# Two-layer graph network on one core: ScalarE writes a second copy of its high parts into PSUM, GpSimd takes every second low part, fold and row sums reordered

## The chip, the cores and the metric

The kernel runs on one core of a Trainium2 chip. The metric is the device time of one execution in microseconds; lower is better. Three runs of the kernel before gave 2404.99, 2405.06 and 2415.74 us, median 2405.06.

## The reference

With 10,000 nodes and 128 features, all in fp32:

```
h  = max(layernorm(x), 0)
x  = x + relu(adj @ (item_feat @ W_item.T + b_item) + h @ W_user.T + b_user)
h  = max(layernorm(x), 0)
A  = adj + I ;  deg = A.sum(axis=1) ;  d = deg ** -0.5
x  = x + (d[:, None] * A * d[None, :]) @ (h @ W.T + b)
```

`adj` is a dense 10000 x 10000 fp32 matrix (400 MB). The second layer needs rows of the first layer's result for all nodes, so a part of `adj` is read twice.

## The kernel before, in words

**Tiling.** The output rows are cut into 20 blocks of 512 (the last has 272). For each block the 10,000 columns of `adj` are walked in 40 units; a unit is a transposed piece of 256 columns for 512 rows, a tile of 128 partitions x 1024 fp32 (512 KB). Unit 39 is a short one of 16 partitions x 512. The loop variable `b` is the block, `k` the place of a unit in the block's order, `u` the unit's number and `g` = u // 2 its group.

**Precision.** A product of two fp32 matrices is made from fp32r parts: ScalarE writes the rounded value (high part, `adj_high`, `round_up`, line 426), and VectorE or GpSimd subtracts it from the raw tile (low part, `adj_low`, `take_low`, lines 614 and 330). TensorE then does high x high, high x low and low x high (lines 754 and 761), six 512-column products for a unit. A unit that is not split is native: four fp32 passes over the raw tile (`native_products`, line 745, two products in the code and four records in the trace), with no work for ScalarE and no low part. `NATIVES` says how many of the groups 18 to 8 are native in each block.

**Two passes.** In the first pass TensorE adds every unit of block b into `z1` with the item features `h_high`, `h_low`; for groups whose second-layer features are known already (g < min(b, 16)) it also adds into `z2` with `s_high`, `s_low`, which makes twelve products for a unit. The second pass reads the groups again that were not known. The first pass lasts from 37 to 1800 us, the second to the end.

**Rings and waits.** Raw tiles lie in 7 slots, filled by SyncE's DMA queue; a slot is free when its row sum and its low part (or its native products) are done. High and low parts lie in rings of 4: ScalarE may round unit n when TensorE has used the high part of n - 4 and the low part of n - 4 has been made; a low part waits until TensorE has used that of n - 4. Every engine works through its own list in the order written; an instruction that waits holds back all behind it.

**VectorE's list in a block of the first pass** (loop at lines 632 to 656): for each k the low part if the unit is its own, then the row sum `acc += raw` in PSUM (`row_sum`, line 629; for k = 0 a copy, line 626). Each row sum waits for the one before it. Behind k = 0's low part it folds the sums of the block before (`fold_sums`, line 618: first half plus ScalarE's copy of the second half). At fixed k it does the statistics of a layer norm (`ln_start`, k = 3 and, with the first residual, k = 14), shifts (`ln_shift`, k = 7 and 19, line 561), degrees (k = 10 and 16), the support's bias (k = 32) and the second-layer features (`second_features`, k = 37).

**GpSimd** takes the low parts of odd u while b < `SHARED` = 14, each only when the low part of the unit before it is done, and the powers (`power`, line 321) at k = 4, 11 and 15. **ScalarE** rounds, applies norms and at k = 3 does `take_z(b - 1)`: the relu of z1 (line 443) waits for TensorE's last product of the block before; behind it come the copy of z2 (line 449), and then the copy of half the row sums into `fold` (line 451). **TensorE** does the degree products at k = 2 (`degree_sums`, line 784) and turns r at k = 7 (`turn_r`, line 776).

Of the kernel before, what the change touches and what calls it, by code (L numbers as in the profile page):

```python
# [5 lines left out]
F32 = mybir.dt.float32  # L6
# [20 lines left out]
NATIVES = [11, 10, 8, 6, 5, 4, 2, 1, 0, 0, 0, 0, 0, 0, 0, 0, 0, 0, 0, 0]  # L27
SHARED = 14
# [120 lines left out]
SPLITS = [t for t in PLAN if t.split]  # L149
FIRST_PASS = [[t for t in PLAN if t.phase == 1 and t.b == b] for b in range(BLOCKS)]  # L150
SECOND_PASS = [[t for t in PLAN if t.phase == 2 and t.b == b] for b in range(BLOCKS)]
SUMMED = sum(t.phase == 1 for t in PLAN)


def gnn_two_layers(nc, x, adj_main, adj_edge, adj_rest, adj_corner, item_t, w_item_t, b_item4, w_user_t, b_user,
                   w_out_t, b_out4, out):
    ctx = ExitStack()
    with ctx:
# [6 lines left out]
        def sem(name):  # L165
# [40 lines left out]
        mv = {k: sb(f"mv_{k}", [P, CHUNKS, 2]) for k in "u2"}  # L206
        var = {k: sb(f"var_{k}", [P, CHUNKS]) for k in "u2"}
# [9 lines left out]
        h_banks = [ps_s, ps_d, z2, z1]  # L217
# [15 lines left out]
        lows_made = sem("lows_made")  # L233
        pool_lows = sem("pool_lows")
# [7 lines left out]
        STAGES = ("u_stats", "u_aggr", "u_var", "u_rstd", "u_shift", "u_norm", "u_turned", "u_relu", "u_added",  # L242
                  "z1_summed", "r_relu", "r_turned", "x1_made", "l2_stats", "l2_aggr", "l2_var",
# [25 lines left out]
        def high(t):  # L269
            return adj_high[t.ring][0:t.rows, 0:t.cols]  # L270

# [13 lines left out]
        def _(sp):  # L285
# [8 lines left out]
            for t in PLAN:  # L294
                if t.at < RAW:
                    sp.wait_ge(h_mm, min(2 * (PIECES + t.at - RAW) + 2, BLOCKS))
                else:
                    before = PLAN[t.at - RAW]
                    if before.phase == 1:
                        sp.wait_ge(row_sums, before.at + 1)  # L300
                    if before.split:
                        wait_low(sp, before)
                    else:
                        sp.wait_ge(natives_used, before.n + 1)
# [4 lines left out]
        def _(pool):  # L309
# [13 lines left out]
            def take_low(t):  # L323
# [3 lines left out]
                before = SPLITS[t.n - 1]  # L327
                if not before.pool:
                    pool.wait_ge(lows_made, before.m + 1)
                pool.tensor_tensor(low(t), raw(t), high(t).bitcast(F32), ALU.subtract).then_inc(pool_lows, 1)  # L330

            def degree_power(e):
                if e:
                    pool.wait_ge(S["d_made"], done(e - 1))
                power(dpow, deg1, "deg_safe", "deg_pow", e)

            for b in range(BLOCKS):
                for k, t in enumerate(FIRST_PASS[b]):
                    if k == 4:
                        power(rstd["u"], var["u"], "u_var", "u_rstd", b)  # L340
                    if b:
                        if k == 11:
                            degree_power(b - 1)
                        if k == 15:
                            power(rstd["2"], var["2"], "l2_var", "l2_rstd", b - 1)
# [3 lines left out]
            power(rstd["2"], var["2"], "l2_var", "l2_rstd", LAST)  # L349
# [30 lines left out]
        def _(act):  # L380
# [46 lines left out]

            def store_x1(e):
# [519 lines left out]
```

## Time and profile before

| | before |
|---|---|
| median of three runs | 2405.06 us |
| the profiled execution | 2403.12 us, span 2401.3 us |
| TensorE products busy | 2314.5 us (96%) |
| VectorE busy | 2185.6 us (91%) |
| ScalarE busy | 1325.1 us (55%) |
| GpSimd busy | 661.1 us (28%) |
| granted TensorE clock | 0.992 of full |
| DMA | 662.67 MB, mean 276 GB/s |

Busy time is the union of an engine's instructions. Products overlap and their ends are modelled, so the distance between their starts says more than their length. In the sections below PE is TensorE, DVE VectorE, ACT ScalarE, POOL GpSimd and SP SyncE; L629 is line 629 of the kernel.

The 20 blocks of the first pass, from one start of line 626 to the next, take 70.6, 75.5, 77.6, 78.3, 81.4, 82.4, 84.8, 85.7, 86.3, 88.4, 89.1, 91.7, 93.4, 95.8, 100.8, 102.6, 105.9, 105.8, 104.2 and 62.6 us (the first starts at 37.1 us, the last is taken to 1800).

### The profile page before, as it was taken

The page shows a single profiled execution, that of the slowest core. Times are in us where ns is not written, and L with a number is a line of the kernel's source. Part 1 is how long each engine was busy: PE and PEld are TensorE (multiplying, and loading weights), DVE is VectorE, ACT ScalarE, POOL GpSimd, SP SyncE. Part 2 cuts the span into 40 slices and gives each one's busy share as a digit, 9 for nine tenths or more (in the row PEclk, how much of TensorE's full clock was granted, in tenths as well). Part 3 has the DMA queues.
Part 4 walks back from the last instruction along what each step waited for, and adds up shares of the span by engine and source line. Part 5 has one row for each costly group of instructions (what it writes and reads, how often), then busy time and mean ns, then how long its engine had stood idle before and what let it go on. Part 6 is the DMA issues. An engine that isn't in the chain of part 4 may idle for free.

```text
span 2401.3 us, 30379 instructions
## 1 busy us (share of the span) xinstructions
PE 2314.5 (96%) x10126; PEld 1803.3 (75%) x10126; DVE 2185.6 (91%) x2480; ACT 1325.1 (55%) x1517; POOL 661.1 (28%) x351
## 2 busy tenths in 40 slices
PE   7999999989999999999999999999999999999998
PEld 5555666667777777777877778787797788888877
DVE  7899998999999988998899999898898999999998
ACT  3334444545555555555545444444457777777775
POOL 1234444554655555554510000000001000000001
PEclk8999999999999999999999999999999999999999
DMA  8888888777777777776756656565579999999997
GB/s 284 308 292 280 268 278 275 253 258 255 257 247 254 252 237 241 243 236 215 244 201 210 226 195 220 197 215 201 171 228 348 403 397 398 382 394 394 387 395 298
DMA packets 193426, 662.67 MB, mean 276 GB/s; under 512 B 22562, under 2 KB 23122, under 8 KB 193268
## 3 DMA queue, kind: packets, MB, share of 16 engines
q1 hardware_dynamic: 174944, 620.45, 73.4%
q10 hardware_dynamic: 13396, 24.27, 2.8%
q0 software_dynamic: 4928, 16.01, 1.8%
q8 instruction: 80, 1.31, 0.2%
q14 instruction: 78, 0.64, 0.1%
HBM read 641.74 MB, written 16.01 MB: 274 GB/s over the span
## 4 chain that ended last, share of the span: by engine, by line
PE 68%; DVE 16%; issue 11%; POOL 3%; DMA 2%; ACT 1%; DVEq 0%; SPq 0%; POOLq 0%; ACTq 0%
PE z L754 42%; PE z L761 22%; DVE acc L629 10%; POOL adj_low L330 2%; DVE adj_low L614 2%; PE z L745 2%; DMA adj<-in_adj_main 1%; DVE acc L626 1%; DVE fold L618 1%; PE ps_s L805 1%; PE ps_r L776 0%; DVE stats L547 0%; DMA s_high<-x_in 0%; DVE stats_u L547 0%; PE z L831 0%
## 5 line engine op out<-in xcount | busy, mean ns | idle before, releaser
L426 ACT ACTIVATE adj_high<-adj 128x1024 fp32r<-128x1024 f32 (+1 forms) x1138 | 1161.4, 1028 | 948.1 <-PE z L754 595.5
L614 DVE TENSOR_TENSOR adj_low<-adj,adj_high 128x1024 fp32r<-128x1024 f32 (+3 forms) x919 | 1082.1, 1187 | 80.7 <-ACT adj_high L426 54.3
L629 DVE TENSOR_TENSOR acc<-acc,adj 128x1024 f32<-128x1024 f32 (+1 forms) x780 | 926.7, 1188 | 27.6 <-DVE acc L629 0.9
L754 PE MATMUL z<-adj_high,h_high 128*128 128x512 f32 (+1 forms) x1692 | 685.4, 406 | 0.0
L330 POOL TENSOR_TENSOR adj_low<-adj,adj_high 128x1024 fp32r<-128x1024 f32 x219 | 527.2, 2407 | 534.5 <-DVE adj_low L614 404.2
L754 PE MATMUL z<-adj_high,h_low 128*128 128x512 f32 (+1 forms) x1692 | 650.0, 385 | 0.0
L761 PE MATMUL z<-adj_low,h_high 128*128 128x512 f32 (+1 forms) x1692 | 529.2, 392 | 63.6 <-POOL adj_low L330 34.6
L754 PE MATMUL z<-adj_high,s_high 128*128 128x512 f32 (+1 forms) x1280 | 496.4, 389 | 1.9 <-ACT adj_high L426 1.9
L754 PE MATMUL z<-adj_high,s_low 128*128 128x512 f32 (+1 forms) x1280 | 492.9, 386 | 0.0
L761 PEld LDWEIGHTS z<-adj_low,h_high 128*128 128x128 f32 x1692 | 306.6, 188 | 165.0 <-POOL adj_low L330 59.5
L761 PE MATMUL z<-adj_low,s_high 128*128 128x512 f32 (+1 forms) x1280 | 390.6, 386 | 0.7 <-DVE adj_low L614 0.3
L754 PEld LDWEIGHTS z<-adj_high,h_high 128*128 128x128 f32 x1692 | 318.9, 188 | 89.8 <-issue 26.4
L754 PEld LDWEIGHTS z<-adj_high,h_low 128*128 128x128 f32 x1692 | 318.9, 188 | 68.2 <-issue 12.0
L754 PEld LDWEIGHTS z<-adj_high,s_high 128*128 128x128 f32 x1280 | 241.5, 189 | 56.3 <-issue 5.8
L761 PEld LDWEIGHTS z<-adj_low,s_high 128*128 128x128 f32 x1280 | 238.8, 189 | 51.9 <-DVE adj_low L614 3.9
L754 PEld LDWEIGHTS z<-adj_high,s_low 128*128 128x128 f32 x1280 | 241.7, 189 | 47.6
L321 POOL TENSOR_TENSOR rstd_u<-var_u,minus_half 128x4 f32<-128x4 f32 x20 | 25.2, 1259 | 427.0 <-DVE var_u L556 425.6
L745 PE MATMUL z<-adj,s_high 128*128 128x512 f32 x200 | 92.7, 606 | 7.4 <-DMA s_high<-x 7.4
L618 DVE TENSOR_TENSOR fold<-acc,fold 128x512 f32<-128x512 f32 (+1 forms) x20 | 13.6, 679 | 81.6 <-ACT fold L451 81.6
L745 PE MATMUL z<-adj,s_low 128*128 128x512 f32 x176 | 79.4, 593 | 0.8 <-ACT r_t L443 0.8
L321 POOL TENSOR_TENSOR dpow<-deg,minus_half 128x4 f32<-128x4 f32 x20 | 36.9, 1844 | 140.5 <-DVE deg L571 140.5
L745 PEld LDWEIGHTS z<-adj,s_high 128*128 128x128 f32 x200 | 38.5, 194 | 48.0 <-issue 46.4
(89 smaller groups left out, 800.5 us busy)
## 6 DMA issues: line engine op xcount, KB each, us to landing
adj<-in_adj_main SPq DMA_DIRECT2D x1146, 512.0 KB, 4.7
adj<-in_adj_rest SPq DMA_DIRECT2D x46, 272.0 KB, 3.0
x_in<-in_x ACTq DMA_DIRECT2D x40, 256.0 KB, 4.2
adj<-in_item_t SPq DMA_DIRECT2D x10, 512.0 KB, 7.2
x_dram<-x ACTq DMA_DIRECT2D x20, 256.0 KB, 3.7
out_dram<-normed POOLq DMA_DIRECT2D x19, 256.0 KB, 5.0
part_dram<-part ACTq DMA_DIRECT2D x18, 256.0 KB, 2.0
x<-x_dram POOLq DMA_DIRECT2D x10, 256.0 KB, 6.3
```

The source lines that it names most:

```text
L321: pool.tensor_tensor(dst[:, :], src[:, :], minus_half[:, :], ALU.pow).then_inc(S[signal], 1)
L330: pool.tensor_tensor(low(t), raw(t), high(t).bitcast(F32), ALU.subtract).then_inc(pool_lows, 1)
L426: act.activation(high(t), raw(t), ACT.Copy).then_inc(highs_made, 1)
L614: dve.tensor_tensor(low(t), raw(t), high(t).bitcast(F32), ALU.subtract).then_inc(lows_made, 1)
L618: dve.tensor_tensor(fold[:, 0:width(e)], acc[:, 0:width(e)], fold[:, 0:width(e)], ALU.add).then_inc(S["fold_made"], 1)
L626: dve.tensor_copy(acc[:, 0:t.cols], raw(t)).then_inc(row_sums, 1)
L629: dve.tensor_tensor(acc[0:t.rows, 0:t.cols], acc[0:t.rows, 0:t.cols], raw(t), ALU.add).then_inc(row_sums, 1)
L745: last = pe.matmul(z[:, 0:w], chunk(whole_of(t.g), j % CHUNKS)[0:t.rows, :], raw(t)[:, i * w:(i + 1) * w], start=starts and i == 0, stop=e ...
L754: last = pe.matmul(z[:, 0:w], chunk(features[k], first + i)[0:t.rows, :], high(t)[:, i * w:(i + 1) * w], start=starts and i == 0 and k == ...
L761: last = pe.matmul(z[:, 0:w], chunk(features[0], first + i)[0:t.rows, :], low(t)[:, i * w:(i + 1) * w], start=False, stop=ends and i == le ...
L805: last = pe.matmul(ps_s[0:rows, c * F:(c + 1) * F], turned[:, c * P:c * P + rows], wo[:, :], start=True, stop=True)
```

## The change

The PSUM tensors `ps_s` and `ps_d` (512 columns each) go, and `ps_high` (1024 columns) takes their place; the support and degree products share `ps_r` with the turned r, with waits for that. For each low part that VectorE makes in the first pass ScalarE writes, right behind the rounding, a second copy of the high part into `ps_high` (`copy_up`), after VectorE's low part before has been made; VectorE subtracts from there. GpSimd takes odd units in all 20 blocks (`SHARED` = 20) and no longer waits for the low part of the unit before; it also makes the shifts and `d_sb`, for which VectorE writes `minus`. The low parts of the first three units of a block (those of VectorE) come before the fold. ScalarE's copy of half the sums moves ahead of `take_z`. Row sums that are not each led by a VectorE low part, with the next one also led by one, are done in two halves of 512 columns, and `row_sums` counts by 2 for a unit. `NATIVES` falls by one group in block 1 and by one in block 7.

```diff
-NATIVES = [11, 10, 8, 6, 5, 4, 2, 1, 0, 0, 0, 0, 0, 0, 0, 0, 0, 0, 0, 0]
-SHARED = 14
+AHEAD = 3
+LAG = 0
+NATIVES = [11, 9, 8, 6, 5, 4, 2, 0, 0, 0, 0, 0, 0, 0, 0, 0, 0, 0, 0, 0]
+SHARED = 20
...
+def halved():
+
+    out = set()
+    for units in FIRST_PASS:
+        low_first = [k >= AHEAD and by_vector(t) for k, t in enumerate(units)] + [True]
+        for k in range(1, UNITS):
+            if len(units[k].parts) == 2 and not (low_first[k] and low_first[k + 1]):
+                out.add(units[k].at)
+    return out
...
-        z1, z2, ps_t, ps_r, ps_s, ps_d = (bank(n) for n in ("z1", "z2", "ps_t", "ps_r", "ps_s", "ps_d"))
+        z1, z2, ps_t, ps_r = (bank(n) for n in ("z1", "z2", "ps_t", "ps_r"))
         acc = bank("acc", UNIT)
+        ps_high = bank("ps_high", UNIT)
...
                 if t.n >= RING:
                     pool.wait_ge(lows_used, t.n - RING + 1)
-                before = SPLITS[t.n - 1]
-                if not before.pool:
-                    pool.wait_ge(lows_made, before.m + 1)
                 pool.tensor_tensor(low(t), raw(t), high(t).bitcast(F32), ALU.subtract).then_inc(pool_lows, 1)
 
+            def shifts(key, prefix, k):
+                power(rstd[key], var[key], prefix + "_var", prefix + "_rstd", k)
+                pool.wait_ge(S[prefix + "_minus"], done(k))
+                pool.wait_ge(S[prefix + "_rstd"], done(k))
+                pool.tensor_tensor(shift[key][:, :], minus[key][:, :], rstd[key][:, :], ALU.mult).then_inc(
+                    S[prefix + "_shift"], 1)
...
+            def copy_up(t):
+
+                if t.m:
+                    act.wait_ge(lows_made, t.m)
+                elif t.phase == 1:
+                    act.wait_ge(h_sum, BLOCKS)
+                act.activation(high_in_psum(t).bitcast(F32R), raw(t), ACT.Copy).then_inc(psum_highs, 1)
...
+            def half_of_sums(e):
+                act.wait_ge(row_sums, 2 * UNITS * (e + 1))
+                if e:
+                    act.wait_ge(S["deg_mm"], done(e - 1))
+                act.activation(fold[:, 0:width(e)], acc[:, width(e):2 * width(e)], ACT.Copy).then_inc(S["acc_half"], 1)
...
                     if k == 3 and b:
+                        half_of_sums(b - 1)
                         take_z(b - 1)
...
                     if t.split:
                         round_up(t)
+                    if t.at >= LAG and by_vector(PLAN[t.at - LAG]):
+                        copy_up(PLAN[t.at - LAG])
...
             def take_low(t):
-                dve.wait_ge(highs_made, t.n + 1)
+                if t.phase == 1:
+                    dve.wait_ge(psum_highs, t.m + 1)
+                    known_high = high_in_psum(t)
+                else:
+                    dve.wait_ge(highs_made, t.n + 1)
+                    known_high = high(t).bitcast(F32)
                 if t.n >= RING:
                     dve.wait_ge(lows_used, t.n - RING + 1)
-                dve.tensor_tensor(low(t), raw(t), high(t).bitcast(F32), ALU.subtract).then_inc(lows_made, 1)
+                dve.tensor_tensor(low(t), raw(t), known_high, ALU.subtract).then_inc(lows_made, 1)
...
-                    dve.tensor_copy(acc[:, 0:t.cols], raw(t)).then_inc(row_sums, 1)
-                else:
-                    dve.wait_ge(row_sums, t.at)
-                    dve.tensor_tensor(acc[0:t.rows, 0:t.cols], acc[0:t.rows, 0:t.cols], raw(t), ALU.add).then_inc(
-                        row_sums, 1)
+                    dve.tensor_copy(acc[:, 0:t.cols], raw(t)).then_inc(row_sums, 2)
+                    return
+                if t.at in HALVED:
+                    for i in range(2):
+                        at = slice(i * width(t.b), (i + 1) * width(t.b))
+                        dve.wait_ge(row_sums, 2 * t.at - 1 + i)
+                        dve.tensor_tensor(acc[:, at], acc[:, at], raw(t)[:, at], ALU.add).then_inc(row_sums, 1)
+                    return
+                dve.wait_ge(row_sums, 2 * t.at)
+                dve.tensor_tensor(acc[0:t.rows, 0:t.cols], acc[0:t.rows, 0:t.cols], raw(t), ALU.add).then_inc(
+                    row_sums, 2)
...
-                    if k == 7:
-                        ln_shift("u", "u", b)
                     if b:
-                        if k == 10:
+                        if k == 6:
                             degrees(b - 1)
                         if k == 14:
                             first_residual(b - 1)
-                        if k == 16:
-                            scales(b - 1)
-                        if k == 19:
-                            ln_shift("2", "l2", b - 1)
...
-                    if t.split and not t.pool:
+                    if k == 0:
+                        for ahead in FIRST_PASS[b][:AHEAD]:
+                            if by_vector(ahead):
+                                take_low(ahead)
+                        if b:
+                            fold_sums(b - 1)
+                    if by_vector(t) and k >= AHEAD:
                         take_low(t)
-                    if k == 0 and b:
-                        fold_sums(b - 1)
                     row_sum(t, k)
...
-                        if k == 2:
+                        if k == 4:
                             degree_sums(b - 1)
-                        if k == 7:
+                        if k == 9:
                             turn_r(b - 1)
```

Counted in the kernels: in the first pass VectorE makes 487 low parts before and 375 after (20 of each the short unit 39), GpSimd 219 and 335.

## Rows read from the trace of the kernel before

**Rows 1.** Windows: blocks 4, 10, 13 and 16, and a stretch of the second pass.

```profile
core 0: us, PE busy (x) PEld busy (x) DVE busy (x) ACT busy (x) POOL busy (x), PEclk, DMA share, GB/s
...
339.10:420.50 81.40, 76.99 (x296) 53.43 (x295) 74.21 (x87) 38.50 (x49) 38.26 (x17) 0.98 0.80 265
...
848.10:937.20 89.10, 87.44 (x389) 69.79 (x388) 81.91 (x93) 49.42 (x59) 50.44 (x22) 1.00 0.72 243
...
1122.30:1218.10 95.80, 94.66 (x425) 76.67 (x423) 83.78 (x93) 49.32 (x59) 48.04 (x21) 1.00 0.69 226
...
1421.50:1527.40 105.90, 103.81 (x461) 84.77 (x459) 96.97 (x112) 49.53 (x59) 5.71 (x3) 0.98 0.60 204
...
1860.00:2260.00 400.00, 399.59 (x1762) 324.73 (x1761) 363.15 (x344) 305.09 (x292) 16.39 (x30) 1.00 1.01 394
```

**Rows 2.** Timeline of TensorE: start, length, then instruction (x is how many merged).

```profile
1000.23 0.39 PE L754 MATMUL z<-adj_high,h_high 128*128 128x512 f32 x1
1000.46 0.40 PE L754 MATMUL z<-adj_high,h_low 128*128 128x512 f32 x1
...
122.12 2.31 PE L745 MATMUL z<-adj,s_low 128*128 128x512 f32 x5
...
340.39 0.95 PE L784 MATMUL ps_d<-ones_col,fold 128*128 128x1 f32 x8
```

**Rows 3.** Timeline of VectorE in block 4: whole units, then the short unit.

```profile
395.67 1.22 DVE L614 TENSOR_TENSOR adj_low<-adj,adj_high 128x1024 fp32r<-128x1024 f32 x1
396.80 2.56 DVE L629 TENSOR_TENSOR acc<-acc,adj 128x1024 f32<-128x1024 f32 x2
...
410.67 0.68 DVE L629 TENSOR_TENSOR acc<-acc,adj 16x512 f32<-16x512 f32 x1
411.27 1.20 DVE L614 TENSOR_TENSOR adj_low<-adj,adj_high 128x1024 fp32r<-128x1024 f32 x1
```

**Rows 4.** Timeline at the start of block 5, VectorE and then ScalarE.

```profile
412.40 2.55 DVE L629 TENSOR_TENSOR acc<-acc,adj 128x1024 f32<-128x1024 f32 x2
419.75 0.69 DVE L618 TENSOR_TENSOR fold<-acc,fold 128x512 f32<-128x512 f32 x1 [4.80 <-ACT fold L451]
420.55 1.23 DVE L626 COPY acc<-adj 128x1024 f32<-128x1024 f32 x1
...
412.61 1.06 ACT L426 ACTIVATE adj_high<-adj 128x1024 fp32r<-128x1024 f32 x1 [0.92 <-DMA adj<-in_adj_main]
417.25 0.69 ACT L443 ACTIVATE r_t<-z,bu 128x512 f32<-128x512 f32 x1 [3.58 <-PE z L761]
...
419.71 2.95 ACT L426 ACTIVATE adj_high<-adj 128x1024 fp32r<-128x1024 f32 x3
```

**Rows 5.** Waits over the whole span: us in total, times, longest.

```profile
POOL adj_low L330 <- DVE adj_low L614: 404.2, 138, 12.1
...
DVE fold L618 <- ACT fold L451: 81.6, 20, 6.6
...
DVE adj_low L614 <- ACT adj_high L426: 54.3, 67, 4.8
```

**Rows 6.** Groups by shape: count, then busy us, mean ns of one.

```profile
L561 DVE SCALAR_TENSOR_TENSOR shift_u<-mv_u,rstd_u 128x4 f32<-128x4 f32 x20 | 21.0, 1050 | 0.0
...
L593 DVE TENSOR_TENSOR normed<-ps_s,bo_all 128x512 f32<-128x512 f32 x19 | 13.0, 682 | 0.0
...
L451 ACT ACTIVATE fold<-acc 128x512 f32<-128x512 f32 x19 | 11.3, 592 | 0.0
...
L602 DVE TENSOR_TENSOR s_low<-normed,s_high 128x512 fp32r<-128x512 f32 x16 | 10.8, 678 | 0.0
...
L418 ACT ACTIVATE s_high<-normed 128x512 fp32r<-128x512 f32 x16 | 10.1, 633 | 0.5
...
L556 DVE TENSOR_SCALAR var_u<-mv_u 128x4 f32<-128x4 f32 x20 | 4.1, 206 | 0.7
```

**Rows 7.** The tile adj_low: ns shortest/median/longest, first and last start.

```profile
L614 DVE TENSOR_TENSOR adj_low<-adj,adj_high x919: 423/1221/1937, 44.1 to 2390.9; 128x1024 fp32r<-128x1024 f32 x165, 16x512 fp32r<-16x512 f32 x10, 128x544 fp32r<-128x544 f32 x8, 16x272 fp32r<-16x272 f32 x1
L330 POOL TENSOR_TENSOR adj_low<-adj,adj_high x219: 2358/2403/3576, 45.5 to 1208.9; 128x1024 fp32r<-128x1024 f32 x110
```

More of the change, by code:

```diff
@@ L149, with by_vector @@
 SPLITS = [t for t in PLAN if t.split]
+def by_vector(t):
+    return t.split and not t.pool
+def halved():
[6 more added lines that the diff above has]
+    return out
 FIRST_PASS = [[t for t in PLAN if t.phase == 1 and t.b == b] for b in range(BLOCKS)]
@@ L270, in high, with high_in_psum @@
             return adj_high[t.ring][0:t.rows, 0:t.cols]
+        def high_in_psum(t):
+            return ps_high[0:t.rows, 0:t.cols]
         def low(t):
@@ L339, in _ @@
                     if k == 4:
-                        power(rstd["u"], var["u"], "u_var", "u_rstd", b)
+                        shifts("u", "u", b)
                     if b:
@@ L344, in _ @@
                         if k == 15:
[L345 removed]
+                            shifts("2", "l2", b - 1)
                     if t.pool:
@@ L348, in _ @@
             degree_power(LAST)
-            power(rstd["2"], var["2"], "l2_var", "l2_rstd", LAST)
+            shifts("2", "l2", LAST)
             pool.wait_ge(S["fold_made"], done(LAST))
@@ L592, in support_bias @@
                 for rows, lo, hi in spans(e):
-                    last = dve.tensor_tensor(normed[0:rows, lo:hi], ps_s[0:rows, lo:hi], bo_all[0:rows, lo:hi], ALU.add)
+                    last = dve.tensor_tensor(normed[0:rows, lo:hi], ps_r[0:rows, lo:hi], bo_all[0:rows, lo:hi], ALU.add)
                 last.then_inc(S["sup_bias"], 1)
@@ L781, in degree_sums @@
                 if e:
-                    pe.wait_ge(S["deg_safe"], done(e - 1))
+                    pe.wait_ge(S["sup_bias"], done(e - 1))
                 for c, rows in chunks(e):
-                    last = pe.matmul(ps_d[0:rows, c:c + 1], fold[:, c * P:c * P + rows], ones_col[:, :],
+                    last = pe.matmul(ps_r[0:rows, c:c + 1], fold[:, c * P:c * P + rows], ones_col[:, :],
                                      start=True, stop=True)
@@ L801, in support @@
                 pe.wait_ge(S["h2_relu"], done(e))
-                if e:
-                    pe.wait_ge(S["sup_bias"], done(e - 1))
+                pe.wait_ge(S["x1_made"], done(e))
                 for c, rows in chunks(e):
-                    last = pe.matmul(ps_s[0:rows, c * F:(c + 1) * F], turned[:, c * P:c * P + rows], wo[:, :],
+                    last = pe.matmul(ps_r[0:rows, c * F:(c + 1) * F], turned[:, c * P:c * P + rows], wo[:, :],
                                      start=True, stop=True)
```

56 lines of the change are left out of this document (26 added, 30 removed).

## The prediction

> **What bounds the kernel now.** I read the windows first, cut at the block starts (the VectorE copy of line 626) and ending with a stretch of the second pass [rows 1]. The reader should see three regimes. In the second pass the DMA share is 1.01 at 394 GB/s: that stretch is at the limit of its transfers, the change leaves its work alone, and it moves in time as a whole. In the blocks of the first pass (37 to 1800 us) the DMA share is 0.80 and less, so the limit is an engine. Next the spacing of starts, not the durations, because instructions overlap. TensorE starts a 512-column product every 0.23 us; five records of a native product take 2.31 us, so (2.31 - 0.59)/4 = 0.43 us each; a set of eight short ones takes 0.95 us [rows 2]. The second pass confirms the rate: 1762 products in 400 us are 0.227 us each [rows 1]. VectorE goes from a low part to a row sum in 1.13 us, but from a row sum to the next row sum in 2.56 - 1.23 = 1.33 us, since the second waits for the first to finish; a 512-column instruction leaves after 0.60 us [rows 3].
>
> With these I make two demands for each block. TensorE, a unit: native 4 x 0.43 = 1.72 us, first pass alone 6 x 0.227 = 1.36, both passes 12 x 0.227 = 2.72; besides them some 4.0 us per block of short products (16 at about 0.11, twelve transposes at no more, and the user product, 0.86). Block 4 has 10 native, 8 double and 22 single units, one of them half size: 17.2 + 21.8 + 29.2 + 4.0 = 72.2 us, where it took 81.4 [rows 1]. Block 16: 32 double, 8 single, 101.4 us of 105.9. Block 13: 93.2 of 95.8. Summed over 20 blocks TensorE wants 1642 us of 1763: 121 us is the most that any cure of its waits can give.
>
> VectorE in block 4: 15 whole low parts and one short, 17.6 us; 40 row sums, 39 x 1.13 + 0.6 = 44.7; 24 of them follow a row sum directly, 24 x 0.20 = 4.8; fold 0.8 with 4.8 us of idling ahead of it; the rest, 8.7 us, are statistics, shifts and features. That is all of the 81.4 us: blocks 0 to 8 are bound by VectorE, including a stall at the block's start. That stall is seen at 415 us: the last row sums end at 414.96, ScalarE starts the relu at 417.25 because it waits for TensorE, and VectorE folds only at 419.75 [rows 4]. It sums to 81.6 us over 20 blocks [rows 5]. From block 9 on TensorE's demand is the larger.
>
> **The change, part by part.**
>
> The copy in PSUM. For every low part that VectorE keeps in the first pass (375 after; 487 before) ScalarE runs one more 128x1024 copy. Three of its copies take 2.95 us, so (2.95 - 1.06)/2 = 0.95 us each [rows 4]. No row shows a copy from SBUF to PSUM: the nearest are 512-column ones, SBUF to SBUF 633 ns and PSUM to SBUF 592 ns [rows 6], so I bound it between 0.90 and 1.00 us and take 0.95. A pair of units (one low part for VectorE, one for GpSimd) then costs ScalarE 3 x 0.95 = 2.85 us, against VectorE's 1.13 + 4 x 0.60 = 3.54. In blocks of 89 us it had 49.4 us busy [rows 1]; 20 more copies make 68. It fits, but it is in order: the copy for the next low part waits for the last one, for there is one buffer, and the rounding of the following units stands behind that wait, and TensorE waits for those. VectorE does two row sums (2.4 us) between two low parts, so the copy hides while ScalarE is no more than 1.3 us late. Its jobs between units are of one or two microseconds (from the relu to the next rounding, three copies, 2.46 us [rows 4]) and mostly fit in that and the 0.7 us that it gains per pair. I charge 1 us per block, between 0 and 4.
>
> VectorE's own subtraction. Its operand in PSUM costs nothing: 512 columns take 682 ns from PSUM and SBUF, 678 ns from SBUF alone [rows 6]. The Trainium skill speaks against this: VectorE: DVE Perf Modes, section on the TRN2 errata, gives 120 cycles of fixed cost for a PSUM source and 58 for an SBUF source. By it each of the 375 would cost 65 ns more, 24 us in all; by the rows 4 ns, 1.5 us. The sum goes by the rows.
>
> GpSimd. The low part of line 330 has a median of 2403 ns and a longest of 3576, VectorE's 1221 and 1937 [rows 7]: now and then one waits for the other. The order written out by hand keeps this rare and costs GpSimd 404.2 us of waiting [rows 5], which bounds nothing while it idles. With one operand in PSUM that meeting ends; two or three of a block's low parts lengthened by a part of 1937 - 1221 = 716 ns are some 0.3 us per block off VectorE. The Trainium skill (SBUF — State Buffer, section SBUF: two separate sides) says that a VectorE instruction with two SBUF inputs and a GpSimd instruction exclude each other for the whole instruction; the excess of 1173 ns on the longest, about one VectorE low part, agrees. By that rule only the features' instructions (k = 37) still collide. I charge 0.5 us per block for them, between 0 and 2.4, one GpSimd instruction.
>
> In blocks 14 to 19 GpSimd takes 19 of 40 low parts each: VectorE loses 19 x 1.13 = 21.5 us per block and gets far under TensorE (78 against 101). GpSimd has 19 x 2.4 = 46 us of work in 106. TensorE's demand stays, so all that can come back is its own waiting there: 105.9 - 101.4 = 4.5 us in block 16. Block 13, which already shares, waits 2.6 us; with the start mended I take 2.0.
>
> Fold. The copy of half the sums moves ahead of the relu and no longer waits for TensorE, and VectorE has two low parts to do first. At 415 us the rounded unit 2 is there from 413.67 [rows 4], so low part 2 would fill 1.1 us and the fold follow at 416 instead of 419.75. The 4.1 us per block (81.6/20) go, and up to 1.1 us come back where copy 2 waits for low part 0. The degree products move from k = 2 to 4 and VectorE's reading of them from k = 10 to 6: VectorE may stop there until TensorE is at unit 4. By then it has done some 12 us since the last row sum, and TensorE's four units take 5.4 to 6.9, so I cost that at nothing; if TensorE is 4 us late, it costs those.
>
> Halved row sums. Nearly all are cut: 39 x (1.20 - 1.13) = 2.7 us added, the 24 x 0.20 = 4.8 of block 4 gone: 2.1 us less. In fully split blocks (20 x 0.20 = 4.0 against 2.7) 1.3 us less.
>
> Small steps. A shift takes 1050 ns on VectorE though a like-sized one-input instruction takes 206 [rows 6]: it too meets GpSimd, and I price the second norm's like it.  Both go to GpSimd; two negations at about 0.1 us come. That is 1.5 us off VectorE per block. GpSimd's small product shows in no row: between 0.1 us and the 2.4 of its largest; ScalarE needs it some seven units later, so nothing is charged. Two groups less are native: TensorE's demand falls by 0.7 us in blocks 1 and 7, VectorE does two low parts more in all.
>
> **The sum.** Block 4, VectorE: 81.4 - 4.8 - 2.1 - 1.5 - 0.3 = 72.7 us, TensorE 72.2. Where both are that close they hold each other up; blocks 13 and 16 stand 2.6 and 4.5 us above demand, and I take 3.5 including the charges for copy and collision: 76, 5.4 less than before. The same sums for blocks 0 to 8 give 3.0, 4.5, 5.1, 3.8, 5.4, 4.9, 5.6, 4.4 and 3.7: 40 us. Blocks 9 to 13 come to TensorE's demand plus 2: 4.1, 2.1, 2.0, 1.0 and 0.7: 10 us. Blocks 14 to 19: 2.9, 1.9, 2.5, 2.4, 1.0 and 3.0: 14 us. Together 64 us. The profiled execution took 2403.1 us around a span of 2401.3, the median of the runs 2405.1, 2 us more: 2405 - 64 = 2341 us.
>
> **The rivals.** (a) The hold-ups eat the gain. If coupling costs 7 us per block instead of 3.5 in blocks 0 to 8 and TensorE's waits in the later blocks come mostly from latency (one more copy in the chain ring slot, rounding, copy, low part), some 30 us remain: 2375. For it: that chain is 1 us longer; VectorE already waits for high parts. Against: that is 54.3 us over 919 low parts [rows 5], so most are ready early. (b) ScalarE becomes the pacemaker, slower than before. If it is late by more than 1.3 us as a rule, each pair costs VectorE 1.1 us more (4.6 for 3.5). All 135 whole low parts of blocks 0 to 8 would lose 148 us against the 40 won, 2405 + 108 - 24 (later blocks) = 2490; from about 60 of the 135 on the change is a loss. A pair's 2.85 us against 3.54 speaks against it. (c) Nearly nothing changes: only the start's stall moves to the next wait, and TensorE stands as long as before: within 12 us of 2405. (d) The waits go almost wholly; 95 us of the 121: 2310.
>
> **How the numbers follow.** Forecast (gain of 45 to 85 us) 0.55; (a) 0.20; (d) 0.08; (c) 0.07; (b) 0.10. The range reaches over (a) and to (d)'s edge, leaving out (b), (c) and the far side of (d): 2305 to 2388. About 0.5% (12 us) is what a measurement of this kernel can tell from no change: faster 0.83, same 0.07, slower 0.10.
>
> **What would show it.** Right: no idling ahead of the fold beyond 1 us; row sums of 512 columns 0.60 us apart; VectorE's low parts at 1.22 us with no 1.9 among them; 335 low parts on GpSimd near 2.4; block 4 near 76 us, block 16 near 103. Wrong: VectorE waiting for the new ScalarE copy by more than 4 us per block, ScalarE's copies to PSUM over 1.1 us, VectorE stopping at the degrees for TensorE, GpSimd's low parts named as what TensorE waits for in blocks 14 to 19. The second pass must keep its length of about 601 us.

## The result, and the profile after

The changed kernel takes 2320.56 us (median of four runs, 2317.99 to 2324.44) against 2405.96 us for the kernel before (median of four, the three above and one of 2406.86): 0.9638 of its time, 95% interval 0.9607 to 0.9668. Forecast were 2341 us and a gain of 64; 85 came. The profiled execution is the longest of the four (2324.4 us, span 2322.6) and stands 78.7 us under that of before.

The windows again, cut at the starts of the blocks; these answer to [rows 1]: blocks 4, 10, 13 and 16, and then the whole second pass.

```profile
core 0: us, PE busy (x) PEld busy (x) DVE busy (x) ACT busy (x) POOL busy (x), PEclk, DMA share, GB/s
...
327.20:401.20 74.00, 73.12 (x295) 52.46 (x294) 71.73 (x124) 51.67 (x63) 37.10 (x20) 1.00 0.84 288
...
801.10:886.60 85.50, 85.50 (x388) 70.16 (x387) 78.03 (x128) 66.95 (x80) 49.21 (x25) 1.00 0.77 253
...
1065.80:1159.40 93.60, 93.60 (x424) 76.88 (x424) 79.97 (x128) 67.22 (x80) 49.23 (x25) 1.00 0.68 231
...
1355.00:1456.80 101.80, 101.80 (x461) 83.67 (x460) 79.39 (x128) 67.57 (x80) 49.20 (x25) 1.00 0.64 212
...
1718.00:2322.00 604.00, 593.85 (x2629) 477.87 (x2627) 537.06 (x552) 445.25 (x442) 38.76 (x67) 1.00 0.98 380
```

The first column is the block's length. The reader should see that in blocks 10, 13 and 16 TensorE is busy without a gap (85.50 of 85.50), and that the granted clock is 1.00 where blocks 4 and 16 had 0.98. Over all 20 blocks the times are 71.8, 71.6, 72.0, 72.7, 74.0, 75.6, 78.9, 81.7, 80.6, 83.1, 85.5, 88.2, 91.0, 93.6, 96.4, 99.2, 101.8, 101.9, 100.5 and 59.8 us (the last is taken to 1719). Against the demands: blocks 8 to 17 take TensorE's demand plus 0.4 to 1 us, blocks 1 to 7 between 1 and 4 us more than the larger of the two demands. Blocks 0 to 8 gave 44 us (40 forecast), 9 to 13 gave 17 (10), 14 to 19 gave 22 (14). Two us of these 83 went into a later start of block 0 (39.1 for 37.1) and two into the second pass.

The timeline at the start of block 5, VectorE and then ScalarE, answers to [rows 4].

```profile
396.82 2.49 DVE L681 TENSOR_TENSOR acc<-acc,adj 128x512 f32<-128x512 f32 x4
399.21 1.21 DVE L663 TENSOR_TENSOR adj_low<-adj,ps_high 128x1024 fp32r<-128x1024 f32 x1
400.34 0.69 DVE L667 TENSOR_TENSOR fold<-acc,fold 128x512 f32<-128x512 f32 x1
401.16 1.23 DVE L675 COPY acc<-adj 128x1024 f32<-128x1024 f32 x1
...
399.34 0.60 ACT L481 ACTIVATE fold<-acc 128x512 f32<-128x512 f32 x1 [0.85 <-DVE acc L681]
399.96 0.69 ACT L490 ACTIVATE r_t<-z,bu 128x512 f32<-128x512 f32 x1
401.33 0.60 ACT L496 ACTIVATE part<-z 128x512 f32<-128x512 f32 x1 [0.69 <-PE z L810]
```

The copy of half the sums runs under a low part, and VectorE goes from there to the fold with no idling; before, it stood for 4.80 us. Four half row sums take 2.49 us, (2.49 - 0.69)/3 = 0.60 us apart.

The waits over the whole span answer to [rows 5].

```profile
POOL adj_low L355 <- ACT adj_high L459: 728.8, 286, 11.0
ACT adj_high L459 <- PE z L803: 201.9, 317, 2.6
DVE adj_low L663 <- ACT ps_high L467: 185.6, 151, 4.0
...
ACT ps_high L467 <- DVE adj_low L663: 98.9, 80, 2.7
```

The fold is gone from this list. GpSimd waits more than before, but for high parts. The new wait is VectorE's for ScalarE's copy, 185.6 us; only 27.3 of them lie before 640 us, in blocks 0 to 7, where VectorE still counts.

What TensorE gains by it stands in the third number behind the count, its idle time ahead of the products with a low part, before and after: 63.6 us fall to 5.4.

```profile
L761 PE MATMUL z<-adj_low,h_high 128*128 128x512 f32 (+1 forms) x1692 | 529.2, 392 | 63.6 <-POOL adj_low L330 34.6
...
L810 PE MATMUL z<-adj_low,h_high 128*128 128x512 f32 (+2 forms) x1700 | 520.9, 386 | 5.4 <-POOL adj_low L355 2.5
```

The tile adj_low (ns shortest/median/longest) answers to [rows 7]; the first row is the second pass, the second the first pass.

```profile
L663 DVE TENSOR_TENSOR adj_low<-adj,adj_high x432: 422/1224/1228, 1715.5 to 2312.2; 128x1024 fp32r<-128x1024 f32 x135, 16x512 fp32r<-16x512 f32 x7, 128x544 fp32r<-128x544 f32 x2
L663 DVE TENSOR_TENSOR adj_low<-adj,ps_high x375: 416/1211/1223, 46.2 to 1713.5; 128x1024 fp32r<-128x1024 f32 x166, 16x512 fp32r<-16x512 f32 x11, 128x544 fp32r<-128x544 f32 x11
L355 POOL TENSOR_TENSOR adj_low<-adj,adj_high x335: 1355/2407/2436, 46.6 to 1714.1; 128x1024 fp32r<-128x1024 f32 x158, 128x544 fp32r<-128x544 f32 x10
```

No low part of the first pass is lengthened any more: the longest are 1223 and 2436 ns, where they were 1937 and 3576.

### The profile page after: what moved, and what is told of

Read it like the earlier page. It is cut to its first block, busy times and chain, and to the rows that moved or that the text cites. A ratio compares the mean times of both kernels' runs of the same rounds, so it can differ in the third digit from the quotient of the medians.

```text
span 2322.6 us, 32032 instructions
## 1 busy us (share of the span) xinstructions
PE 2285.9 (98%) x10134; PEld 1806.6 (78%) x10134; DVE 2045.3 (88%) x3088; ACT 1639.6 (71%) x1896; POOL 892.5 (38%) x527
## 4 chain that ended last, share of the span: by engine, by line
PE 83%; DVE 7%; issue 5%; DMA 3%; ACT 1%; POOL 1%; ACTq 0%; DVEq 0%; POOLq 0%; SPq 0%
PE z L803 51%; PE z L810 25%; PE z L794 4%; DVE acc L681 3%; DMA adj<-in_adj_main 2%; DVE adj_low L663 2%; PE ps_r L852 1%; PE z L878 1%; PE ps_r L825 1%; PE ps_t L820 1%; POOL adj_low L355 1%; PE ps_r L833 1%; ACT ps_high L467 0%; DMA s_high<-x 0%; ACT adj_high L459 0%
## 5 line engine op out<-in xcount | busy, mean ns | idle before, releaser
L459 ACT ACTIVATE adj_high<-adj 128x1024 fp32r<-128x1024 f32 (+1 forms) x1142 | 1156.6, 1024 | 525.1 <-PE z L803 201.9
L355 POOL TENSOR_TENSOR adj_low<-adj,adj_high 128x1024 fp32r<-128x1024 f32 (+1 forms) x335 | 785.3, 2346 | 731.1 <-ACT adj_high L459 728.8
L681 DVE TENSOR_TENSOR acc<-acc,adj 128x512 f32<-128x512 f32 (+1 forms) x1480 | 899.1, 676 | 2.4 <-issue 0.2
L803 PE MATMUL z<-adj_high,h_high 128*128 128x512 f32 (+2 forms) x1700 | 689.8, 407 | 1.9 <-ACT r_t L490 1.9
L803 PE MATMUL z<-adj_high,h_low 128*128 128x512 f32 (+2 forms) x1700 | 651.8, 384 | 0.0
L663 DVE TENSOR_TENSOR adj_low<-adj,ps_high 128x1024 fp32r<-128x1024 f32 (+2 forms) x375 | 434.3, 1158 | 186.0 <-ACT ps_high L467 185.6
L663 DVE TENSOR_TENSOR adj_low<-adj,adj_high 128x1024 fp32r<-128x1024 f32 (+2 forms) x432 | 504.1, 1188 | 59.6 <-ACT adj_high L459 37.6
L810 PE MATMUL z<-adj_low,h_high 128*128 128x512 f32 (+2 forms) x1700 | 520.9, 386 | 5.4 <-POOL adj_low L355 2.5
L467 ACT ACTIVATE ps_high<-adj 128x1024 fp32r<-128x1024 f32 (+2 forms) x375 | 363.4, 969 | 99.7 <-DVE adj_low L663 98.9
L803 PEld LDWEIGHTS z<-adj_high,h_high 128*128 128x128 f32 (+1 forms) x1700 | 319.4, 188 | 93.6 <-issue 26.3
L803 PEld LDWEIGHTS z<-adj_high,h_low 128*128 128x128 f32 (+1 forms) x1700 | 319.6, 188 | 69.1 <-issue 13.6
```

The costliest lines, as they stand in the source:

```text
L459: act.activation(high(t), raw(t), ACT.Copy).then_inc(highs_made, 1)
L467: act.activation(high_in_psum(t).bitcast(F32R), raw(t), ACT.Copy).then_inc(psum_highs, 1)
L663: dve.tensor_tensor(low(t), raw(t), known_high, ALU.subtract).then_inc(lows_made, 1)
L681: dve.tensor_tensor(acc[:, at], acc[:, at], raw(t)[:, at], ALU.add).then_inc(row_sums, 1)
L803: last = pe.matmul(z[:, 0:w], chunk(features[k], first + i)[0:t.rows, :], high(t)[:, i * w:(i + 1) * w], start=starts and i == 0 and k == ...
L810: last = pe.matmul(z[:, 0:w], chunk(features[0], first + i)[0:t.rows, :], low(t)[:, i * w:(i + 1) * w], start=False, stop=ends and i == le ...
```

## The experiments

Ratios are to runs of the kernel before on the same chip; the changed kernel's is 0.9638. Times of different groups are compared by these ratios.

### The start of the block alone, and undone

To the kernel before, with `half_of_sums` taken out of `take_z` as in the change:

```diff
                     if k == 3 and b:
+                        half_of_sums(b - 1)
                         take_z(b - 1)
...
+                    if k == 0:
+                        for ahead in FIRST_PASS[b][:3]:
+                            if ahead.split and not ahead.pool:
+                                take_low(ahead)
+                        if b:
+                            fold_sums(b - 1)
-                    if t.split and not t.pool:
+                    if t.split and not t.pool and k >= 3:
                         take_low(t)
-                    if k == 0 and b:
-                        fold_sums(b - 1)
```

> The kernel before with one part added: the low parts of the first three units ahead of the fold, and half the sums copied ahead of the relu. Theory: the 4 us of each start go; blocks 0 to 8 gain 3 to 4 us each and the later ones 1 to 1.5: 35 to 55 us less, ratio 0.977 to 0.985. Rival (the stall only moves): under 15 us, ratio over 0.994.

Measured: 2351.99 us, 0.9767 (0.9753 to 0.9782), some 56 us less, a little more than forecast: the start alone is two thirds of the gain. Undone in the changed kernel:

```diff
-AHEAD = 3
+AHEAD = 1
...
-                        half_of_sums(b - 1)
                         take_z(b - 1)
...
                     act.activation(part[:, 0:width(e)], z2[:, 0:width(e)], ACT.Copy).then_inc(S["part_made"], 1)
+                half_of_sums(e)
```

> The changed kernel with the block's start as before: only the low part of unit 0 comes ahead of the fold, and ScalarE copies half the sums behind the relu and the copy of z2. Theory: VectorE idles some 4 us at each start again; in blocks 1 to 8 most of that is lost, and in the later ones the low parts after the start come late and TensorE waits about 1 us: 30 to 50 us above the changed kernel, ratio to the kernel before 0.976 to 0.985. Rival (with the low parts shared in all blocks VectorE catches up): within 10 us of the changed kernel, ratio under 0.968.

Measured: 2358.47 us, 0.9798 (0.9778 to 0.9819), about 38 us over the changed kernel. The wait is back as it was, 82.9 us:

```profile
DVE fold L666 <- ACT fold L481: 82.9, 20, 7.2
```

### GpSimd's share, alone, with the start, and undone

To the kernel before:

```diff
-SHARED = 14
+SHARED = 20
```

> The kernel before with one part added: GpSimd takes every second low part in all 20 blocks, in the fixed order. Theory of the prediction (blocks 14 to 19 have only TensorE's own waiting of 3 to 5 us each to give, and some of it remains): 8 to 18 us less than before, ratio 0.9925 to 0.9967. Rival (GpSimd's 2.4 us make the low parts late): no gain or a loss.

Measured: 2389.18 us, 0.9922 (0.9907 to 0.9937), 19 us less. The start and the share together:

> The kernel before with two parts added: the block's start reordered, and GpSimd sharing in all blocks. Alone they gave ratios of 0.9767 and 0.9922. Theory (both remove the same waits of TensorE in blocks 14 to 19, so they overlap there): together 0.974 to 0.976. Rival (they add up): 0.969.

Measured: 2353.0 us, 0.9764 (0.9749 to 0.9779): no different from the start alone. Block 16 shows why. The windows of that block in three kernels (share alone, start alone, both):

```profile
1417.20:1519.60 102.40, 102.17 (x461) 83.65 (x460) 83.63 (x93) 49.36 (x59) 50.44 (x22) 1.00 0.66 211
```

```profile
1381.10:1483.00 101.90, 101.90 (x461) 83.75 (x460) 97.29 (x112) 49.32 (x58) 5.71 (x3) 1.00 0.65 212
```

```profile
1384.80:1487.00 102.20, 102.20 (x462) 83.98 (x461) 82.69 (x93) 49.31 (x58) 50.47 (x22) 1.00 0.67 211
```

Each of the two brings the block to within 1 us of TensorE's demand (101.4) by itself, from 105.9; with the start alone VectorE is busy 97.29 of 101.90 us and still does not hold it up. They remove the same 4 us. In the changed kernel it is otherwise:

```diff
-SHARED = 20
+SHARED = 14
```

> The changed kernel with GpSimd taking low parts in blocks 0 to 13 only. In blocks 14 to 18 VectorE then has one row sum (1.13 us) between two low parts to hide the copy (0.95 us and a wait on either side), so a unit takes about 2.35 us, 40 of them and 8 us of the rest make 102 us against TensorE's 96 to 101. Theory: blocks 14 to 18 lose 3 to 6 us each against the changed kernel: 2335 to 2350. Rival (ScalarE with 80 copies a block in order becomes the pacemaker): 15 us and more per block, over 2390.

Measured: 2356.36 us, 0.9777 (0.976 to 0.9793), 33 us more, above my range and far from the rival's. Blocks 14 to 18 take 104.5, 105.2, 105.2, 104.5 and 103.3 us, 3 to 8 us more each, and block 19 some 6 more. The timeline of VectorE and then ScalarE, from the first units of block 17:

```profile
1479.49 1.21 DVE L663 TENSOR_TENSOR adj_low<-adj,ps_high 128x1024 fp32r<-128x1024 f32 x1
1480.62 1.22 DVE L684 TENSOR_TENSOR acc<-acc,adj 128x1024 f32<-128x1024 f32 x1
1481.80 1.22 DVE L663 TENSOR_TENSOR adj_low<-adj,ps_high 128x1024 fp32r<-128x1024 f32 x1
...
1480.74 1.03 ACT L467 ACTIVATE ps_high<-adj 128x1024 fp32r<-128x1024 f32 x1 [3.40 <-DVE adj_low L663]
1481.70 1.04 ACT L459 ACTIVATE adj_high<-adj 128x1024 fp32r<-128x1024 f32 x1
1483.06 1.03 ACT L467 ACTIVATE ps_high<-adj 128x1024 fp32r<-128x1024 f32 x1 [0.31 <-DVE adj_low L663]
```

With one row sum between two low parts the single buffer sets the pace: low part 1.21, copy 1.03, their hand-overs, 2.31 us a unit (1479.49 to 1481.80) against 2.26 without waits. That is 2 us over 40 units. More is lost where no row sum stands between two low parts, ahead of the fold: VectorE waits 1.09 us for the copy twice there (1470.03 and 1472.35), the relu stands behind these copies in ScalarE's list, and TensorE waits 3.0 us for it. Over block 16 VectorE is busy 98.51 us and waits 6.2 for the copy, 104.7 of 105.20 us: it holds the block up. So the share is worth nothing beside the new start, and 33 us once the copy in PSUM is there: the copy is what makes it necessary.

### The copy in PSUM undone, with and without the order

VectorE reads `high(t)` in SBUF, `copy_up` is not called.

```diff
-                if t.phase == 1:
-                    dve.wait_ge(psum_highs, t.m + 1)
-                    known_high = high_in_psum(t)
-                else:
-                    dve.wait_ge(highs_made, t.n + 1)
-                    known_high = high(t).bitcast(F32)
+                dve.wait_ge(highs_made, t.n + 1)
+                known_high = high(t).bitcast(F32)
...
-                    if t.at >= LAG and by_vector(PLAN[t.at - LAG]):
-                        copy_up(PLAN[t.at - LAG])
-            for t in PLAN[SUMMED - LAG:SUMMED]:
-                if by_vector(t):
-                    copy_up(t)
```

> The changed kernel with one part undone: VectorE subtracts the high part that lies in SBUF, ScalarE makes no second copy; GpSimd still works without a fixed order. Theory (the meeting of VectorE's two-input low parts with GpSimd's matters): VectorE's low parts go from 1.21 us to lengths of up to 3.6, some 15 us more per fully split block on VectorE, which costs time in blocks 1 to 8 (VectorE-bound) and little from block 9 on; 2380 to 2410 us. Rival (what counted was only the rigid order and the block's start): low parts stay near 1.22 us, ScalarE is relieved of 375 copies, and the time is that of the changed kernel or less, 2310 to 2325.

Measured: 2385.94 us, 0.9902 (0.9887 to 0.9918), 64 us over the changed kernel, though ScalarE has 375 copies less. 45 of them lie in blocks 0 to 8 and 19 in blocks 9 to 13, where I had expected little. The tile adj_low, and then the group of VectorE's whole low parts, say where they go:

```profile
L654 DVE TENSOR_TENSOR adj_low<-adj,adj_high x807: 420/1225/3450, 45.4 to 2376.0; 128x1024 fp32r<-128x1024 f32 x151, 128x544 fp32r<-128x544 f32 x6, 16x512 fp32r<-16x512 f32 x5
L355 POOL TENSOR_TENSOR adj_low<-adj,adj_high x335: 1350/2406/4702, 46.7 to 1777.3; 128x1024 fp32r<-128x1024 f32 x158, 128x544 fp32r<-128x544 f32 x10
```

```profile
L654 DVE TENSOR_TENSOR adj_low<-adj,adj_high 128x1024 fp32r<-128x1024 f32 x740 | 1059.1, 1440 | 131.6 <-ACT adj_high L459 104.9 <-PE z L801 0.2
```

The mean whole low part over both passes is 1440 ns, (1440 - 1224) x 740 = 160 us of lengthening, and all of it falls on the first pass, since in the second these take 1223 ns; the longest took 3450 ns, a low part and nearly a whole one of GpSimd. Then with the fixed order of before added back:

```diff
                     pool.wait_ge(lows_used, t.n - RING + 1)
+                before = SPLITS[t.n - 1]
+                if not before.pool:
+                    pool.wait_ge(lows_made, before.m + 1)
```

> As the one before, but GpSimd again waits for the low part of the unit ahead of its own, as in the kernel before. Theory: the order avoids most of the meetings, so VectorE's low parts are near 1.25 us, GpSimd's work is delayed by one VectorE low part, and what the copy in PSUM buys over this order is small: 2325 to 2345. Rival (the copy in PSUM carries the gain): 2370 to 2400.

Measured: 2334.96 us, 0.9692 (0.9675 to 0.971), 13 us over the changed kernel. The order does not end the meetings, as I had expected of it: the mean whole low part is 1306 ns, and the longest are 2943 on VectorE and 3622 on GpSimd. It cuts the 160 us of lengthening to (1306 - 1224) x 740 = 61. So of the 64 us, 51 are got back by three lines with a wait, and the copy in PSUM, the part that the change is named after, is worth 13 us.

### Whole row sums, and the native groups of before

To the changed kernel:

```diff
-HALVED = halved()
+HALVED = set()
```

> The changed kernel with whole row sums. Each row sum that follows another waits 0.20 us longer, and the halves' 0.07 us are saved: 1.3 to 2.5 us more per block on VectorE. Theory: that shows only in blocks 1 to 8, 8 to 16 us in all: 2329 to 2337. Rival (it is hidden, or halving is worth more because it frees raw tiles earlier): within 4 us of the changed kernel, or 20 us and more above.

Measured: 2334.03 us, 0.9685 (0.9671 to 0.97), 11 us more, 9 of them in blocks 2 to 9. And the native groups:

```diff
-NATIVES = [11, 9, 8, 6, 5, 4, 2, 0, 0, 0, 0, 0, 0, 0, 0, 0, 0, 0, 0, 0]
+NATIVES = [11, 10, 8, 6, 5, 4, 2, 1, 0, 0, 0, 0, 0, 0, 0, 0, 0, 0, 0, 0]
```

> The changed kernel with the native groups of the kernel before (10 in block 1, 1 in block 7). By the demands VectorE loses 1.1 us in each of the two blocks and TensorE gains 0.7: VectorE was the larger by 0.9 and 1.1 us, so the two blocks should be 0 to 2 us shorter together; ratio 0.962 to 0.964. Rival (TensorE is what holds them): 1.4 us longer.

Measured: 2321.08 us, 0.9641 (0.9625 to 0.9657): no difference. Block 7 takes 81.8 us with one native group and 81.7 with none.

### Two copies

```diff
-                act.activation(high_in_psum(t).bitcast(F32R), raw(t), ACT.Copy).then_inc(psum_highs, 1)
+                act.activation(high_in_psum(t).bitcast(F32R), raw(t), ACT.Copy).then_inc(first_copies, 1)
+                act.wait_ge(first_copies, t.m + 1)
+                act.activation(high_in_psum(t).bitcast(F32R), raw(t), ACT.Copy).then_inc(psum_highs, 1)
```

> The changed kernel with each copy into PSUM made twice, one after the other, so that ScalarE is about 1.1 us later for every VectorE low part of the first pass (rival b of the prediction: ScalarE as pacemaker). A pair of units then costs ScalarE some 4.0 us against VectorE's 3.5. Theory: blocks 5 to 8 lose 0.5 us a pair, 5 to 10 us each, blocks 9 to 11 a little, and from block 12 on TensorE's demand hides it: 25 to 50 us above the changed kernel, ratio 0.974 to 0.985. Rival (latency of the chain counts in all blocks): 90 us and more above, ratio over 1.0.

Measured: 2409.97 us, 0.9998 (0.9989 to 1.0008), 87 us over the changed kernel: near the rival's number, above mine. The timeline in block 10, VectorE and then ScalarE, and the windows of blocks 8 and 16:

```profile
907.05 1.22 DVE L666 TENSOR_TENSOR adj_low<-adj,ps_high 128x1024 fp32r<-128x1024 f32 x1 [0.28 <-ACT ps_high L470]
...
910.95 1.22 DVE L666 TENSOR_TENSOR adj_low<-adj,ps_high 128x1024 fp32r<-128x1024 f32 x1 [0.28 <-ACT ps_high L470]
...
904.95 1.01 ACT L468 ACTIVATE ps_high<-adj 128x1024 fp32r<-128x1024 f32 x1
905.99 1.03 ACT L470 ACTIVATE ps_high<-adj 128x1024 fp32r<-128x1024 f32 x1
906.95 1.99 ACT L460 ACTIVATE adj_high<-adj 128x1024 fp32r<-128x1024 f32 x2
```

```profile
673.50:765.40 91.90, 86.45 (x365) 66.88 (x364) 78.44 (x129) 86.03 (x100) 49.27 (x25) 0.96 0.74 235
1435.00:1538.20 103.20, 102.17 (x461) 83.64 (x460) 79.44 (x129) 87.04 (x100) 49.28 (x25) 1.00 0.65 209
```

A pair takes 3.90 us, as expected, but ScalarE's other jobs come on top: 20 x 3.90 = 78, and 92 to 93 us are measured for each of blocks 7 to 11. I had compared pairs alone and left out the rest: ScalarE is busy 86.03 of the 91.90 us of block 8, so 8 us are other jobs and 6 us are waits, most of them (4.7) for the low part before. The clock is 0.96 in that block, but TensorE's demand with it, some 83 us, stays under 91.9. Against the changed kernel blocks 6 to 9 lost 9 to 11 us each, blocks 10 to 13 4 to 7, and from block 14 on it was 1 or 2. So the mechanism was the theory's (a pacemaker where TensorE's demand is lower), not latency in all blocks; its size was the rival's. It also tells how far the changed kernel is from it: ScalarE is busy 66.33 us in block 8 there, against 80.6 us that the block takes.

### Two attempts at a faster kernel

ScalarE's relu first, then the half, then the copy of z2:

```diff
-                        half_of_sums(b - 1)
                         take_z(b - 1)
...
                     S["r_relu"], 1)
+                half_of_sums(e)
```

> The changed kernel with ScalarE's relu ahead of the copy of half the sums, and that copy ahead of the copy of z2: a half-way order. Theory (in early blocks TensorE waits 1.5 to 2.5 us for the relu, because the half waits for VectorE's last row sum; in late blocks the half would again wait for TensorE, where VectorE has time to spare): 0 to 8 us less than the changed kernel, ratio 0.960 to 0.964. Rival (the half must come first, that was the gain): 10 to 20 us more.

Measured: 2321.41 us, 0.963 (0.9616 to 0.9645): the same. The fold waits for the half 6.6 us in all here (12 times, 1.5 at most), against 81.6 in the kernel before, though the half is queued behind the relu again. So the gain of the start does not hang on the half being ahead of the relu. It lies in the low parts ahead of the fold, or in the half being ahead of the copy of z2, which waits for TensorE's last product too; the two were not tried apart. More low parts to GpSimd:

```diff
-pool = split and phase == 1 and b < SHARED and u % 2 == 1 and u < UNITS - 1
+pool = split and phase == 1 and b < SHARED and (u % 2 == 1 or 1 <= b < 8 and u % 8 == 4) and u < UNITS - 1
...
-NATIVES = [11, 9, 8, 6, 5, 4, 2, 0, 0, 0, 0, 0, 0, 0, 0, 0, 0, 0, 0, 0]
+NATIVES = [11, 8, 7, 5, 4, 3, 1, 0, 0, 0, 0, 0, 0, 0, 0, 0, 0, 0, 0, 0]
```

> The changed kernel with GpSimd taking also the even units 4, 12, 20, 28 and 36 in blocks 1 to 7, where VectorE still holds the blocks up, and one native group less in blocks 1 to 6. By the demands VectorE falls to 65.5 to 72.5 us in these blocks and TensorE to 66.2 to 76.9, GpSimd has up to 60 us of work. Theory: these seven blocks come to TensorE's demand plus 1 to 2 us: 12 to 20 us less than the changed kernel, ratio 0.955 to 0.959. Rival (two GpSimd low parts in a row, 4.8 us, are what TensorE then waits for): no gain, ratio 0.963 and above.

Measured: 2329.22 us, 0.9663 (0.9647 to 0.9679): no gain, and some 6 us slower, though the two intervals overlap. Block 4 takes 79.3 us for 74.0. The blocks are cut at VectorE's copy, and TensorE enters block 4 late: 317 products fall into it instead of 295. It was held up at the end of block 3: TensorE, VectorE and GpSimd, then windows around it.

```profile
313.97 0.39 PE L803 MATMUL z<-adj_high,h_low 16*128 16x512 f32 x1
317.75 0.79 PE L810 MATMUL z<-adj_low,h_high 16*128 16x512 f32 x1 [3.39 <-DVE adj_low L663]
...
319.49 0.63 PE L803 MATMUL z<-adj_high,h_high 128*128 128x512 f32 x1
319.92 0.63 PE L803 MATMUL z<-adj_high,h_low 128*128 128x512 f32 x1
...
313.88 3.21 DVE L649 SCALAR_TENSOR_TENSOR x<-normed,d_sb,x 128x128 f32<-128x128 f32 x4
317.03 0.67 DVE L663 TENSOR_TENSOR adj_low<-adj,ps_high 16x512 fp32r<-16x512 f32 x1
...
313.92 2.50 POOL L355 TENSOR_TENSOR adj_low<-adj,adj_high 128x1024 fp32r<-128x1024 f32 x1 [6.90 <-ACT adj_high L459]
```

```profile
317.00:324.50 7.50, 6.75 (x15) 5.02 (x16) 7.16 (x11) 3.52 (x4) 2.39 (x1) 0.54 0.67 226
324.50:331.00 6.50, 6.50 (x23) 4.02 (x22) 4.66 (x16) 4.20 (x6) 1.77 (x1) 1.00 0.37 117
```

The features' four instructions have two inputs in SBUF and meet a GpSimd low part: 3.21 us instead of the 1.13 that they took in the kernel before at 409 us. The low part behind them is late, TensorE stands for 3.39 us, and then its clock is granted at half. Other blocks came out from 2.3 us shorter to 0.6 longer than in the changed kernel; that VectorE's lower demand bought nothing in block 7 (82.2 us) I can't explain: low parts of both engines and the relu each hold TensorE up there for 0.7 to 1.6 us. No kernel tried beats the changed one.

## Why the prediction was right, and where its sizes were off

**What bounds it.** The 121 us ceiling held: blocks 8 to 17 sit 0.4 to 1 us above the worked-out demand. Saying which engine bounds which block was right for 1 to 7 and for 9 on. Block 0 gained nothing (71.8 us for 70.6); ScalarE waits there for raw tiles, 35.8 us in all.

**The fold.** Right, and its share was undersized: it was charged as VectorE's idling in blocks 0 to 8 and as "2.6 goes to 2.0" later. Alone it gives 56 us. The term that failed is the 2.0 us kept above TensorE's demand in blocks 9 to 19: 0.4 to 1 stayed, some 15 us over these blocks. That is the whole distance between the forecast's 64 us and the 78.7 between the profiled executions (4 us more in blocks 0 to 8 and 4 less at the two ends cancel); the other 7 us up to the 85 of the medians lie in the profiled executions, the changed one being the longest of its four and that of before shorter than all of its four. In that term lay the low parts behind the fold: in the kernel before TensorE waited 2.1 us for one in block 16, and that wait cost more than its length, as the last section shows; in the changed kernel no wait for a low part is left in that block.

**GpSimd's share.** "VectorE gets far under TensorE" in blocks 14 to 19 was true (79.39 of 101.80) and beside the point: it gives nothing once the start is mended. Its worth, 33 us, is that it undoes a cost of the copy, one that the prediction saw for pairs (two row sums to hide a copy) and not for the case without sharing.

**The copy in PSUM.** ScalarE's copies leave at 0.95 us, as taken; their mean length is 1014 ns against 1056 into SBUF. VectorE's low parts from PSUM take 1211 ns at the median, 1224 from SBUF. The fixed cost of 62 cycles more that the Trainium skill (VectorE: DVE Perf Modes, the TRN2 errata) gives for a PSUM source, by estimate 65 ns, is not there: the rows decided rightly. The rule of the Trainium skill (SBUF — State Buffer, section SBUF: two separate sides) that a VectorE instruction with two SBUF inputs and a GpSimd instruction exclude each other agrees with 3450 and 4702 ns in the kernel with high parts in SBUF and no order, and with 1223 and 2436 with the copy in PSUM. The charge for VectorE waiting on the copy, 1 us per block, was 1.7 us in block 4 and 3.8 in block 7: low by 1 to 3. In block 16 the wait is 22.0 us. The prediction had named more than 4 us per block as a sign of being wrong; it is none there, because VectorE is busy only 79.39 of 101.80 us and TensorE waits for no low part. The charge for collisions in the features, 0.5, was near: the four take 370 ns each in the mean where they had 424, but the low part of the features (`s_low`), two inputs in SBUF as well, takes 1141 where it had 678.

**Small steps.** By their own numbers (two shifts at 1.05, less two negations at 0.1) they come to 1.9 us per block, not the 1.5 of the sum; over blocks 0 to 8 that is under 4 us.

**Halved row sums.** 1.3 to 2.1 us per block were forecast for VectorE; 11 us in all were measured by undoing them. **Native groups:** nothing, as the demands said. **Rivals.** (a) and (d) lay on either side. The gain of 85 us is at the upper edge of the forecast's own case, and the time is nearer to (d)'s 2310 than to 2341: from block 8 on TensorE's waits did go almost wholly, as (d) has it. (b) is real, one copy away: with two copies per low part the whole gain is gone. That point is passed by 3.9 against 3.5 us a pair plus ScalarE's other jobs and waits, not by the 1.1 us per pair that the rival charged.

**What is left open.** Put on one after the other, the parts give, by the ratios, which make the whole 87 us: start and share together 57 us (0.9764); then halved row sums, shifts on GpSimd, the moved degrees and the native groups 17 (0.9692); then the copy in PSUM in place of the order 13 (0.9638). Of the 17 the halves account for 11, by undoing them; the shifts and the degrees were not tried alone. Undone from the changed kernel the parts weigh otherwise (start 38, share 33, copy 64 without the order), so none of these is the worth of a part by itself. Which half of the new start brings its gain is open too. Why blocks 6 and 7 stay 3 to 4 us above both demands isn't settled: neither native groups, nor the relu's place, nor fewer low parts on VectorE moved block 7.

## What to carry to other kernels

An engine that is busy 91% and idles at one place per period may be losing more by that place than by its work: look at what a step at the period's start waits for (here a half-sum queued behind another engine's last products), and put what doesn't depend on it first; here that gave 56 us, though it was not tried which of the two moves was needed. Try the parts alone and together: two of them removed the same wait, and one was only needed because of a third. An in-order engine that gets work between waits is to be budgeted by the whole period, its other jobs included, not by the repeating pair.

## What the runs showed of the hardware

TensorE's waits cost more than their length when the granted clock falls after them. In the kernel before, at the start of block 16, TensorE waited 2.09 us for a low part; from 2.4 us after it on products of 512 columns start 0.43 us apart instead of 0.23, until 1429.7 us. Its timeline, and the window of that stretch:

```profile
1421.46 0.39 PE L754 MATMUL z<-adj_high,h_low 128*128 128x512 f32 x1
1423.94 0.73 PE L761 MATMUL z<-adj_low,h_high 128*128 128x512 f32 x2 [2.09 <-DVE adj_low L614]
...
1426.72 0.63 PE L754 MATMUL z<-adj_high,s_low 128*128 128x512 f32 x1
1427.15 0.63 PE L754 MATMUL z<-adj_high,s_high 128*128 128x512 f32 x1
...
1429.98 0.39 PE L754 MATMUL z<-adj_high,h_low 128*128 128x512 f32 x1
1430.21 0.40 PE L754 MATMUL z<-adj_high,h_high 128*128 128x512 f32 x1
```

```profile
1426.40:1429.70 3.30, 3.30 (x9) 2.54 (x8) 3.23 (x11) 1.06 (x1) 0.93 (x1) 0.50 0.74 259
```

The window's clock is 0.50, 1.2 GHz. Eight products at 0.43 instead of 0.23 us are 1.6 us; the wait itself put 2.48 us between two starts instead of 0.23, 2.25 us more. Together that is most of the 4.5 us by which that block exceeded its demand. The mean clock over the first pass was 0.99 before and is 1.00 after, and (1.00 - 0.99) x 1762 us is too coarse to price it by; before, the windows of blocks 4, 14, 16, 17 and 19 show 0.97 or 0.98, and after the change 1.00 (block 0 has 0.95 in both, and block 1 0.98 after). Not every such wait is followed by a fall: block 18 had one of 2.1 us too, and its window shows 1.00.
